# D added to the tokens' weights on ScalarE, half of the tile transposes in bf16, and eleven places for B's diagonals in a selective-scan layer

## The chip, the cores and the metric

The kernel runs on the 8 cores of one Trainium2 chip. Each core takes one of the four sequences and one half of the 4096 channels; the cores don't talk to each other. The metric is the device time of the slowest core in microseconds (us).

## The reference, cut to what matters

```python
xn = layernorm(x)                                   # x: (4, 2048, 4096)
xp = einsum('bld,rd->blr', xn, x_proj_w)            # 128 columns dt_in, 16 B, 16 C
dt = softplus(einsum('blr,dr->bld', dt_in, dt_proj_w) + dt_proj_b)
h  = exp(dt*A) * h + dt*B*xn                        # scan over 2048 tokens, 16 states per channel
y  = sum_n(h * C) + D * xn
logits = xn @ router_weight.T                       # 64 experts
w  = top-8 of softmax(logits), dense;  w_sum = sum(w)
out = x + y + xn * w_sum + w @ expert_bias
```

Since x is xn times the token's deviation plus its mean, the output holds a term xn * (w_sum + deviation), and D * xn beside it.

## The kernel before, in words

A core holds its channels on partitions and tokens along the free dimension. It works in 4 chunks (k) of 512 tokens (TB). Each chunk has 16 groups (g, of 128 channels, dc within the chunk), and each group 8 steps (j), one for each pair of the 16 states: 128 steps in a chunk, 512 in all (q). A name such as "step 124" means the step within the chunk.

One step is a pipeline over four engines.
- ScalarE (ACT) makes exp(dt*A) for the two states of the step (act_exp, line 682), with a ring of three buffers; before it, it copies the last state of the step three back (act_hst, line 667). The pair for step q waits until both scans of step q - 3 are done.
- TensorE (PE) multiplies dt*xn of the group with diagonal matrices that hold B (pe_b, line 459), so that PSUM holds dt*B*xn; it does so one step ahead and waits for the scans two steps back.
- VectorE (DVE) runs the two scans (line 808), 512 tokens each.
- GpSimd (POOL) multiplies the states with C (pool_c, line 890).
- PE adds the products of two steps back over the states into the PSUM tensor acc by identity matmuls (pe_s, line 488). The first pe_s of a group starts acc with the experts' bias (line 474) and adds D*xn by 8 matmul instructions with D on a diagonal of 64 (idd, lines 477 to 483), which wait for xnt.

Each group also has: the dt product (pe_dt, step 1) and softplus (act_dt, step 3); u = dt*xn on POOL (pool_u, step 2, line 877), its transpose on PE (pe_ut, step 4) and the copy of that (act_ut, step 6); f = xn * weight on POOL (pool_f, step 6, line 901), where the weight of a token, w_sum plus deviation, is broadcast from wsb; and at step 2 of the next group, between its two scans, DVE adds acc to f (dve_fin, line 815), and SyncE (SP) stores the result.

In chunks 0 to 2 the steps also carry the preparation of the next chunk's four tiles (r) of 128 tokens, each 27 steps (FS) after the one before. A tile's phase ph is the step less 27 times its number. At ph 0 to 7 DVE takes the statistics (line 754), from ph 10 ACT normalises the tile in place in four parts (act_norm, line 554), at ph 12, 14, ... 26 PE transposes a block of 512 channels, four transposes (pe_tr, line 390), at ph 14, 16, ... 28 ACT copies the block out as bf16 (act_ev, line 567; blocks 0 to 3 also as f32, line 572, which SP spills to memory), and at ph 15 to 30 PE projects it (pe_pj, line 410), two products a step. At ph 32 ACT copies the projections out (B goes to bnat), ph 33 to 41 make the top-8 weights; act_wt at ph 41 frees the single scratch bank that pe_dt and others fill in turn. SP writes the weights at ph 43 and loads them back, broadcast over partitions, as wsb at ph 44 of the last tile (sp_ws, line 265), which is step 125; they are wanted by the first pool_f of the next chunk.

At the end of a chunk B's diagonals are rewritten. They stand in bd, 8 places of 512 columns, one for each pair of states. In the last group of a chunk ACT writes the set of step j (act_diag, line 643, 8 instructions) at each step j, after the exponentials and after waiting for the product that last read this place:

```python
            if g % NDC == NDC - 1 and g + 1 < NG:
                act_diag(g // NDC + 1, j)
```

PE waits for set j in step j of the next chunk's first group. SP reloads C for the next chunk, one of 8 parts a step, each after the POOL product that last read it (sp_reload, line 276): in SP's order part 3 stands at step 125 and waits for POOL's product of step 123, and sp_ws stands behind it in the same step.

```python
            if q >= 2 and (q - 2) // NJ % NDC == NDC - 1 and (q - 2) // NJ + 1 < NG:
                sp_reload((q - 2) // NJ // NDC + 1, (q - 2) % NJ)
            for r, ph in slots(q):
                ...
                if ph == 44 and r % NTT == NTT - 1:
                    sp_ws(r // NTT)
```

The setup (before the first step) prepares the four tiles of chunk 0 with the same functions, the transposed blocks going through the four halves of be0 and be1, and with DVE copying every second block (dve_ev, line 783). Each engine executes its instructions strictly in the order of its program; the order is written out by hand in the five program functions.

Of the kernel before, what the change touches and what calls it, by code (L numbers as in the profile page):

```python
# [13 lines left out]
TB = 512  # L14
# [6 lines left out]
NQ = NG * NJ  # L21
LAG = 2
FS = 27
HT = TB // 2
# [50 lines left out]
def build_program():  # L75
# [6 lines left out]
    d_dvec = nc.dram_tensor("dvec", [128, NDC], F32, kind="ExternalInput")  # L82
# [15 lines left out]
    dvec = sb("dvec_sb", [128, NDC])  # L98
    idd = sb("idd", [128, NDC * 64])
# [5 lines left out]
    idi = sb("idi", [128, 128], I32)  # L105
    id64 = sb("id64", [128, 64])
    hst = sb("hst", [128, NDC * N])
    bd = sb("bd", [128, NJ * TB])
# [20 lines left out]
    wsb = sb("wsb", [128, 2 * HT])  # L129
    xp16 = sb("xp16", [128, 2 * TB], BF16)  # L130
# [37 lines left out]
    a_w, a_ml = sem("a_w"), sem("a_ml")  # L168
# [26 lines left out]

    def xpn_of(r):
        return xpn[:, (r & 1) * 224 : (r & 1) * 224 + 224]
# [7 lines left out]
    def diag_of(j, c):  # L205
        return bd[:, j * 512 + c * 128 : j * 512 + (c + 1) * 128]
# [52 lines left out]
    def sp_ws(k):  # L259
        SY.wait_ge(l_wr[0], 32 * (k + 1))  # L260
        SY.wait_ge(l_wr[1], 32 * (k + 1))
        if k >= 2:
            SY.wait_ge(g_f, (k - 1) * NDC)
# [15 lines left out]
    def sp_xn(g):  # L279
# [5 lines left out]
        if g >= 2:  # L285
            SY.wait_ge(g_u, g - 1)
            SY.wait_ge(p_s, (g - 2) * NJ + 1)
# [86 lines left out]
    def pe_tr(r, i):  # L374
# [14 lines left out]
        for m in range(4):  # L389
            ti = T.transpose(out[:, m * 128 : (m + 1) * 128],  # L390
                             xt_of(r)[:, (4 * i + m) * 128 : (4 * i + m + 1) * 128], idf[:])
# [51 lines left out]
    def pe_b(q):  # L443
# [13 lines left out]
        for c in range(NTT):  # L457
            for h in (0, 1):
                mi = T.matmul(be[q & 1][:, h * 512 + c * 128 : h * 512 + (c + 1) * 128],  # L459
                              half(uts, g & 1)[h * 64 : h * 64 + 64, c * 128 : (c + 1) * 128],  # L460
                              diag_of(j, c)[h * 64 : h * 64 + 64, :], start=True, stop=True)
        mi.then_inc(p_b, 1)

    def pe_s(q):
# [4 lines left out]
        if j == 0:  # L469
# [7 lines left out]
            T.wait_ge(l_xn[g & 1], 16 * (g // 2 + 1))  # L477
            for ch in (0, 1):
                for h in (0, 1):
                    T.matmul(acc[h * 64 : h * 64 + 64, ch * 512 : ch * 512 + HT],  # L480
                             idd[ch * 64 : ch * 64 + 64, dc * 64 : dc * 64 + 64],
                             half(xnt, g & 1)[ch * 64 : ch * 64 + 64, h * HT : (h + 1) * HT],
                             start=False, stop=False)
# [66 lines left out]
    def act_norm(r, p):  # L550
# [3 lines left out]
        A.activation(x1, x1, AF.Identity, bias=mo(r, 6), scale=mo(r, 5)).then_inc(a_n, 1)  # L554

    def act_ev(r, i):
# [10 lines left out]
        ai = A.activation(half(xn16, i & 1), src[:], AF.Copy, bias=0.0, scale=1.0)  # L567
# [69 lines left out]
    def act_diag(k, j):  # L637

        A.wait_ge(p_b, (k * NDC - 1) * NJ + j + 1)
        for c in range(NTT):  # L640
            for i in (0, 1):
                col = (k & 1) * 64 + c * N + 2 * j + i
                ai = A.activation(diag_of(j, c).rearrange("p (t n) -> p n t", n=2)[:, i, :], id64[:],  # L643
# [13 lines left out]
    def act_ut(g):  # L657
# [3 lines left out]
        A.activation(half(uts, g & 1), scr[:], AF.Copy, bias=0.0, scale=1.0).then_inc(a_scr, 1)  # L661

# [22 lines left out]
    def scalar_program():  # L685
# [33 lines left out]
        for q in range(NQ):  # L719
            g, j = divmod(q, NJ)  # L720
            act_exp(q)
            if j == 3 and g + 1 < NG:
                act_dt(g + 1)
            if j == 6 and g + 1 < NG:
                act_ut(g + 1)
            if g % NDC == NDC - 1 and g + 1 < NG:
                act_diag(g // NDC + 1, j)
# [50 lines left out]
    def dve_ev(r, i):  # L778
# [4 lines left out]
        vi = V.tensor_copy(half(xn16, i & 1), trb[i & 3])  # L783
# [34 lines left out]
    def vector_program():  # L818
        V.wait_ge(g_set, 1)
        V.tensor_scalar(idf[:], idi[:], 0, None, Op.is_equal)  # L820
        V.tensor_scalar(id64[0:64, :], idi[0:64, 0:64], 0, None, Op.is_equal)
# [8 lines left out]
        for dc in range(NDC):  # L830
            V.tensor_scalar(idd[:, dc * 64 : (dc + 1) * 64], id64[:], dvec[:, dc : dc + 1], None, Op.mult)
# [61 lines left out]
    def pool_f(g):  # L893

        k, dc = divmod(g, NDC)
        if dc == 0:
            G.wait_ge(l_ws[k & 1], 32 * (k // 2 + 1))
# [3 lines left out]
        G.tensor_tensor(pair(half(f1, g & 1)),  # L901
# [70 lines left out]
```

## Time and profile before

| | us |
|---|---|
| median of 3 runs | 1606.95 (1606.03 to 1607.95) |
| the profiled execution, device time | 1604.14 |
| its span, slowest core | 1602.6 |
| spans of the 8 cores | 1593.9 to 1602.6 |
| first output addition of DVE (line 815) | 147.43 |
| last one | 1598.50 |

The profile is of one execution on its slowest core; the rows further down come from it. The second table gives chunk 1 of this trace (from 503.66 to 885.25 us) cut at the output additions, which stand at step 2 of each group; the interval numbers are used below.

| interval | steps, from/to | us | | interval | steps | us |
|---|---|---|---|---|---|---|
| 1 | 2 to 10 | 23.41 | | 9 | 66 to 74 | 23.94 |
| 2 | 10 to 18 | 21.69 | | 10 | 74 to 82 | 23.79 |
| 3 | 18 to 26 | 23.74 | | 11 | 82 to 90 | 24.40 |
| 4 | 26 to 34 | 24.32 | | 12 | 90 to 98 | 23.25 |
| 5 | 34 to 42 | 23.19 | | 13 | 98 to 106 | 23.84 |
| 6 | 42 to 50 | 23.41 | | 14 | 106 to 114 | 23.16 |
| 7 | 50 to 58 | 24.96 | | 15 | 114 to 122 | 21.55 |
| 8 | 58 to 66 | 23.56 | | 16 | 122 to step 2 of the next chunk | 29.38 |

The columns of "busy" are the time in which an engine executed something; neighbouring instructions overlap a little at their ends, so the mean duration of one is longer than its share of a long run of them. A row of the chain of waits gives only the part of an instruction by which the chain advanced.

### The profile page before, as it was taken

The page shows a single profiled execution, that of the slowest core. Times are in us where ns is not written, and L with a number is a line of the kernel's source. Part 1 is how long each engine was busy: PE and PEld are TensorE (multiplying, and loading weights), DVE is VectorE, ACT ScalarE, POOL GpSimd, SP SyncE. Part 2 cuts the span into 40 slices and gives each one's busy share as a digit, 9 for nine tenths or more (in the row PEclk, how much of TensorE's full clock was granted, in tenths as well). Part 3 has the DMA queues.
Part 4 walks back from the last instruction along what each step waited for, and adds up shares of the span by engine and source line. Part 5 has one row for each costly group of instructions (what it writes and reads, how often), then busy time and mean ns, then how long its engine had stood idle before and what let it go on. Part 6 is the DMA issues. An engine that isn't in the chain of part 4 may idle for free.

```text
span 1602.6 us, 50532 instructions; the slowest of 8 cores (1593.9 to 1602.6 us)
## 1 busy us (share of the span) xinstructions
PE 1383.3 (86%) x18576; PEld 952.6 (59%) x18576; DVE 1386.8 (87%) x1369; ACT 1079.1 (67%) x2362; POOL 1365.7 (85%) x651
## 2 busy tenths in 40 slices
PE   0668989898988999989998898989898899989987
PEld 0446656565665666666665565656566566666664
DVE  4449898989888898989887989898988899999997
ACT  2556767677777867676768676767777765555563
POOL 1008988889897989888898898888989899999998
PEclk9779999999999999999999999999999999999999
DMA  7655222222233222322235232232122311111110
GB/s 253 157 138 178 67 82 61 88 61 81 68 114 110 68 88 54 95 64 85 61 91 126 55 78 71 65 85 54 35 68 60 115 38 41 42 41 42 41 35 15
DMA packets 124036, 126.90 MB, mean 79 GB/s; under 512 B 75346, under 2 KB 108754, under 8 KB 121554
## 3 DMA queue, kind: packets, MB, share of 16 engines
q1 hardware_dynamic: 123794, 123.66, 28.6%
q8 instruction: 153, 2.51, 0.7%
q14 instruction: 89, 0.73, 0.2%
HBM read 89.80 MB, written 33.82 MB: 77 GB/s over the span
## 4 chain that ended last, share of the span: by engine, by line
PE 45%; issue 17%; DVE 13%; ACT 12%; POOL 8%; DMA 3%; SPq 1%; DVEq 0%; POOLq 0%; ACTq 0%
PE be L459 17%; PE acc L488 16%; DVE ring L808 9%; POOL ring L890 6%; ACT ring L682 5%; PE scr L390 4%; PE fpj L410 3%; ACT bd L643 2%; DVE bns L754 2%; DMA xt_sb<-x 2%; PE acc L480 1%; PE scr L439 1%; POOL us L877 1%; ACT xt_sb L554 1%; ACT uts L661 1%
## 5 line engine op out<-in xcount | busy, mean ns | idle before, releaser
L808 DVE TENSOR_TENSOR_SCAN ring<-ring,hst,be 128x512 f32<-128x512 f32 x1024 | 1241.1, 1263 | 138.9 <-PE be L459 62.1
L890 POOL TENSOR_TENSOR ring<-ring,crep 128x1024 f32<-128x1024 f32 x512 | 1205.0, 2392 | 127.5 <-DVE ring L808 119.8
L682 ACT ACTIVATE ring<-dts,a_neg 128x512 f32<-128x512 f32 x1024 | 674.3, 711 | 51.1 <-DVE ring L808 51.1
L459 PE MATMUL be<-bd,uts 64*128 64x128 f32 x8192 | 601.9, 287 | 49.0 <-DVE ring L808 46.4
L459 PEld LDWEIGHTS be<-bd,uts 64*128 64x128 f32 x8192 | 505.8, 189 | 191.4 <-issue 190.2
L488 PE MATMUL acc<-ring,idf 64*64 64x256 f32 x8192 | 562.5, 390 | 37.3 <-POOL ring L890 30.8
L488 PEld LDWEIGHTS acc<-ring,idf 64*64 64x64 f32 x8192 | 279.2, 133 | 165.9 <-issue 56.2
L410 PE MATMUL fpj<-wcat,xn 128*128 128x224 bf16 x512 | 92.2, 275 | 38.0 <-ACT stg L572 34.2
L567 ACT ACTIVATE xn<-scr 128x512 bf16<-128x512 f32 x96 | 57.2, 596 | 94.0 <-PE fpj L410 82.9
L877 POOL TENSOR_TENSOR us<-dts,xnt 128x512 f32<-128x512 f32 x64 | 83.2, 1300 | 33.9 <-ACT dts L655 30.7
L667 ACT ACTIVATE hst<-ring 128x2 f32<-128x2 f32 x384 | 75.2, 196 | 42.2 <-DVE ring L808 42.0
L652 ACT ACTIVATE dts<-scr,bvec_sb 128x512 f32<-128x512 f32 x64 | 43.9, 685 | 82.6 <-PE scr L432 82.0
L661 ACT ACTIVATE uts<-scr 128x512 f32<-128x512 f32 x64 | 38.0, 594 | 89.5 <-PE scr L439 89.5
L410 PEld LDWEIGHTS fpj<-wcat,xn 128*128 128x128 bf16 x512 | 44.2, 102 | 80.3 <-issue 75.6
L390 PE MATMUL scr<-idf,xt_sb 128*128 128x128 f32 x384 | 62.1, 284 | 33.5 <-ACT dts L652 11.8
L754 DVE BATCH_NORM_STATS2 bns<-xt_sb 128x6 f32<-128x512 f32 x112 | 73.9, 670 | 17.7 <-DMA xt_sb<-x 17.7
L901 POOL TENSOR_TENSOR f<-wsb,xnp 128x512 f32<-128x512 f32 x64 | 83.4, 1303 | 0.0
L390 PEld LDWEIGHTS scr<-idf,xt_sb 128*128 128x128 f32 x384 | 40.3, 141 | 64.9 <-issue 64.9
L554 ACT ACTIVATE xt_sb<-xt_sb,mom 128x1024 f32<-128x1024 f32 x56 | 68.6, 1230 | 0.1
L643 ACT ACTIVATE bd<-id,bnat 128x64 f32<-128x64 f32 x192 | 48.4, 341 | 4.6 <-PE be L459 4.6
L815 DVE TENSOR_TENSOR f<-acc,f 128x512 f32<-128x512 f32 x64 | 43.0, 673 | 7.8 <-PE acc L488 7.0
L480 PE MATMUL acc<-xnt,idd 64*64 64x256 f32 x512 | 45.2, 426 | 0.0
(79 smaller groups left out, 485.9 us busy)
## 6 DMA issues: line engine op xcount, KB each, us to landing
xt_sb<-x SPq DMA_DIRECT2D x14, 2048.0 KB, 9.7
xns<-stg SPq DMA_DIRECT2D x128, 128.0 KB, 2.4
xnt<-xns SPq DMA_DIRECT2D x64, 256.0 KB, 3.3
crep<-bcs SPq DMA_DIRECT2D x32, 512.0 KB, 4.6
xnp<-xns SPq DMA_DIRECT2D x128, 128.0 KB, 3.3
out<-f SPq DMA_DIRECT2D x128, 128.0 KB, 2.5
ring<-wcat SPq DMA_DIRECT2D x4, 896.0 KB, 16.5
bd<-x SPq DMA_DIRECT2D x1, 2048.0 KB, 30.2
```

The lines of the kernel that those rows point to most:

```text
L390: ti = T.transpose(out[:, m * 128 : (m + 1) * 128], xt_of(r)[:, (4 * i + m) * 128 : (4 * i + m + 1) * 128], idf[:])
L410: mi = T.matmul(fpj[:, 0:224], half(xn16, i & 1)[:, m * 128 : (m + 1) * 128], wc3[:, dc, :], start=(dc == 0), stop=False, skip_group_check ...
L459: mi = T.matmul(be[q & 1][:, h * 512 + c * 128 : h * 512 + (c + 1) * 128], half(uts, g & 1)[h * 64 : h * 64 + 64, c * 128 : (c + 1) * 128] ...
L488: mi = T.matmul(acc[h * 64 : h * 64 + 64, ch * 512 : ch * 512 + HT], idf[ch * 64 : ch * 64 + 64, ch * 64 : ch * 64 + 64], half(hC[q % 5], ...
L554: A.activation(x1, x1, AF.Identity, bias=mo(r, 6), scale=mo(r, 5)).then_inc(a_n, 1)
L643: ai = A.activation(diag_of(j, c).rearrange("p (t n) -> p n t", n=2)[:, i, :], id64[:], AF.Copy, bias=0.0, scale=bnat[:, col : col + 1])
L682: A.activation(half(aE[q % 3], i), half(dts, g & 1), AF.Exp, bias=0.0, scale=a_neg[:, n : n + 1]).then_inc(a_ex, 1)
L754: vi = V.bn_stats(bns[:, m * 6 : m * 6 + 6], xt_of(r)[:, m * 512 : (m + 1) * 512])
L808: V.tensor_tensor_scan(half(hE[q % 3], i), half(aE[q % 3], i), be[q & 1].rearrange("p (t n) -> p n t", n=2)[:, i, :], hst[:, n : n + 1], O ...
L877: G.tensor_tensor(half(us, g & 1).rearrange("p (c h t) -> p h c t", c=NTT, h=2), half(dts, g & 1).rearrange("p (h c t) -> p h c t", c=NTT, ...
L890: G.tensor_tensor(hC[q % 5], hE[q % 3], crep[:, j * 1024 : (j + 1) * 1024], Op.mult).then_inc(g_c, 1)
L901: G.tensor_tensor(pair(half(f1, g & 1)), wsb[:, (k & 1) * HT : (k & 1) * HT + HT].unsqueeze(1).to_broadcast([128, 2, HT]), pair(half(xnp, ...
```

## The change

D goes another way: with the weight of a token w and D of a channel, f becomes (w + D) * xn. ACT forms w + D for a group, two activations of 256 columns with D as the bias (act_wd), into the single buffer wd1; POOL multiplies it with xn at step 0 of the group instead of step 6. The matmuls with idd go. Blocks 4 to 7 of each tile (the other core's channels, needed in bf16 only) are normalised into bf16 and transposed in bf16, into the first half of the bank. The diagonals rotate through 11 places, and ACT writes the sets at steps 114, 116, 118 and 121 to 125.

```diff
@@ constants
+NBD = 11
+DP = (114, 116, 118, 121, 122, 123, 124, 125)
@@ tensors (bd, dvec and its host side with D for each half of 64 channels; idd gone)
-    idd = sb("idd", [128, NDC * 64])
+    idb = sb("idb", [128, 128], BF16)
-    bd = sb("bd", [128, NJ * TB])
+    bd = sb("bd", [128, NBD * TB])
+    wd1 = sb("wd1", [128, TB])
@@ helpers
+    def x16_of(r, p):
+        return xt_of(r)[:, p * 1024 : p * 1024 + 512].bitcast(BF16)
+    def bank16(bank):
+        return bank[:, 0 : TB // 2].bitcast(BF16)
-    def diag_of(j, c):
-        return bd[:, j * 512 + c * 128 : j * 512 + (c + 1) * 128]
+    def diag_of(k, j, c):
+        at = (k * NJ + j) % NBD * 512 + c * 128
+        return bd[:, at : at + 128]
@@ sp_ws, sp_xn
-            SY.wait_ge(g_f, (k - 1) * NDC)
+            SY.wait_ge(a_wd, (k - 1) * NDC)
...
-            SY.wait_ge(p_s, (g - 2) * NJ + 1)
@@ pe_tr
-            ti = T.transpose(out[:, m * 128 : (m + 1) * 128],
-                             xt_of(r)[:, (4 * i + m) * 128 : (4 * i + m + 1) * 128], idf[:])
+            if i < 4:
+                ti = T.transpose(out[:, m * 128 : (m + 1) * 128],
+                                 xt_of(r)[:, (4 * i + m) * 128 : (4 * i + m + 1) * 128], idf[:])
+            else:
+                ti = T.transpose(bank16(out)[:, m * 128 : (m + 1) * 128],
+                                 x16_of(r, i // 2)[:, (4 * (i & 1) + m) * 128 : (4 * (i & 1) + m + 1) * 128],
+                                 idb[:])
@@ pe_s
-            T.wait_ge(l_xn[g & 1], 16 * (g // 2 + 1))
-            for ch in (0, 1):
-                for h in (0, 1):
-                    T.matmul(acc[h * 64 : h * 64 + 64, ch * 512 : ch * 512 + HT],
-                             idd[ch * 64 : ch * 64 + 64, dc * 64 : dc * 64 + 64],
-                             half(xnt, g & 1)[ch * 64 : ch * 64 + 64, h * HT : (h + 1) * HT],
-                             start=False, stop=False)
@@ act_norm, act_ev (dve_ev likewise)
-        A.activation(x1, x1, AF.Identity, bias=mo(r, 6), scale=mo(r, 5)).then_inc(a_n, 1)
+        x2 = x1 if p < 2 else x16_of(r, p)
+        A.activation(x2, x1, AF.Identity, bias=mo(r, 6), scale=mo(r, 5)).then_inc(a_n, 1)
...
-        ai = A.activation(half(xn16, i & 1), src[:], AF.Copy, bias=0.0, scale=1.0)
+        ai = A.activation(half(xn16, i & 1), src[:] if i < 4 else bank16(src), AF.Copy, bias=0.0, scale=1.0)
@@ act_diag
-        A.wait_ge(p_b, (k * NDC - 1) * NJ + j + 1)
+        A.wait_ge(a_xp, (k + 1) * NTT)
+        if j >= NBD - NJ:
+            A.wait_ge(p_b, (k * NDC - 1) * NJ + j - (NBD - NJ) + 1)
+        else:
+            A.wait_ge(p_b, (k - 1) * NDC * NJ)
@@ new on ScalarE
+    def act_wd(g):
+        k, dc = divmod(g, NDC)
+        if dc == 0:
+            A.wait_ge(l_ws[k & 1], 32 * (k // 2 + 1))
+        if g >= 1:
+            A.wait_ge(g_f, g)
+        for ch in (0, 1):
+            ai = A.activation(wd1[:, ch * HT : (ch + 1) * HT], wsb[:, (k & 1) * HT : (k & 1) * HT + HT],
+                              AF.Identity, bias=dvec[:, 2 * dc + ch : 2 * dc + ch + 1], scale=1.0)
+        ai.then_inc(a_wd, 1)
@@ scalar_program, loop over q
+            if q == 3:
+                act_wd(0)
             g, j = divmod(q, NJ)
             act_exp(q)
             if j == 3 and g + 1 < NG:
                 act_dt(g + 1)
+            if j == 4 and g + 1 < NG:
+                act_wd(g + 1)
             if j == 6 and g + 1 < NG:
                 act_ut(g + 1)
-            if g % NDC == NDC - 1 and g + 1 < NG:
-                act_diag(g // NDC + 1, j)
+            if g // NDC + 1 < NK:
+                for i in range(NJ):
+                    if g % NDC * NJ + j == DP[i]:
+                        act_diag(g // NDC + 1, i)
@@ vector_program
+        V.tensor_scalar(idb[:], idi[:], 0, None, Op.is_equal)
...
-        for dc in range(NDC):
-            V.tensor_scalar(idd[:, dc * 64 : (dc + 1) * 64], id64[:], dvec[:, dc : dc + 1], None, Op.mult)
@@ pool_f
-        if dc == 0:
-            G.wait_ge(l_ws[k & 1], 32 * (k // 2 + 1))
+        G.wait_ge(a_wd, g + 1)
...
-        G.tensor_tensor(pair(half(f1, g & 1)),
-                        wsb[:, (k & 1) * HT : (k & 1) * HT + HT].unsqueeze(1).to_broadcast([128, 2, HT]),
-                        pair(half(xnp, g & 1)), Op.mult).then_inc(g_f, 1)
+        G.tensor_tensor(half(f1, g & 1), wd1[:], half(xnp, g & 1), Op.mult).then_inc(g_f, 1)
@@ gpsimd_program, loop over q
-            if j == 6:
+            if j == 0:
                 pool_f(g)
```

## Rows read from the trace of the kernel before

**Rows 1.** The page, part 1: busy us, share of the span, instructions.

```profile
PE 1383.3 (86%) x18576; PEld 952.6 (59%) x18576; DVE 1386.8 (87%) x1369; ACT 1079.1 (67%) x2362; POOL 1365.7 (85%) x651
```


**Rows 2.** Windows: us, busy us (xcount) of PE, PEld, DVE, ACT, POOL; clock, DMA share, GB/s.

```profile
548.76:572.50 23.74, 22.85 (x306) 15.62 (x305) 19.98 (x18) 17.37 (x38) 21.94 (x11) 1.00 0.24 57
572.50:596.82 24.32, 22.44 (x308) 15.40 (x307) 23.89 (x28) 15.81 (x37) 22.13 (x11) 1.00 0.37 121
596.82:620.01 23.19, 20.27 (x266) 13.24 (x262) 20.98 (x23) 16.72 (x40) 20.25 (x11) 0.93 0.19 48
...
643.42:668.38 24.96, 24.01 (x321) 16.58 (x321) 22.15 (x23) 16.92 (x39) 22.17 (x11) 1.00 0.37 118
...
691.94:715.88 23.94, 21.60 (x288) 14.43 (x285) 19.93 (x19) 19.86 (x39) 21.53 (x11) 1.00 0.29 68
715.88:739.67 23.79, 22.90 (x308) 15.67 (x307) 20.48 (x20) 15.82 (x36) 21.16 (x11) 1.00 0.26 54
...
834.32:855.87 21.55, 18.88 (x273) 12.83 (x270) 20.64 (x24) 17.47 (x53) 21.28 (x11) 1.00 0.18 39
855.87:885.25 29.38, 23.39 (x290) 15.74 (x290) 21.17 (x20) 26.67 (x81) 22.41 (x11) 0.88 0.70 176
1235.72:1263.49 27.77, 22.58 (x288) 15.20 (x290) 19.99 (x18) 25.49 (x77) 21.80 (x11) 0.88 0.64 186
```


**Rows 3.** The same view of one group of the last chunk.

```profile
1325.46:1346.49 21.03, 18.96 (x274) 13.27 (x273) 19.85 (x18) 12.15 (x19) 21.03 (x11) 1.00 0.17 38
```


**Rows 4.** Chain of waits in a group of chunk 1: start us, us, what.

```profile
717.40 0.59 PE acc L480 x8
...
718.85 0.59 PE scr L390 x4
719.44 0.19 PE fpj L410 x2
719.63 1.09 PE be L459 x16
```


**Rows 5.** The same view of the setup.

```profile
6.96 24.71 DMA xt_sb<-x
...
97.90 0.85 PE be L390 x4
```


**Rows 6.** Groups by shape, whole run: busy us, mean ns, idle before and releasers.

```profile
L682 ACT ACTIVATE ring<-dts,a_neg 128x512 f32<-128x512 f32 x1024 | 674.3, 711 | 51.1 <-DVE ring L808 51.1
...
L901 POOL TENSOR_TENSOR f<-wsb,xnp 128x512 f32<-128x512 f32 x64 | 83.4, 1303 | 0.0
L877 POOL TENSOR_TENSOR us<-dts,xnt 128x512 f32<-128x512 f32 x64 | 83.2, 1300 | 33.9 <-ACT dts L655 30.7 <-DMA xnt<-xns 3.3
...
L390 PE MATMUL scr<-idf,xt_sb 128*128 128x128 f32 x384 | 62.1, 284 | 33.5 <-ACT dts L652 11.8 <-ACT bc L634 10.9 <-ACT uts L661 10.7
L567 ACT ACTIVATE xn<-scr 128x512 bf16<-128x512 f32 x96 | 57.2, 596 | 94.0 <-PE fpj L410 82.9 <-PE scr L390 11.1
...
L661 ACT ACTIVATE uts<-scr 128x512 f32<-128x512 f32 x64 | 38.0, 594 | 89.5 <-PE scr L439 89.5
```


**Rows 7.** Waits, whole run: us in total, times, longest.

```profile
DVE ring L808 <- ACT hst L667: 33.2, 36, 1.8
```


**Rows 8.** Timeline, end of chunk 0: start us, us, engine, line, operation, tiles.

```profile
481.90 2.35 POOL L890 TENSOR_TENSOR ring<-ring,crep 128x1024 f32<-128x1024 f32 x1 [1.16 <-DVE ring L808]
...
484.81 1.19 SPq L265 DMA_DIRECT2D wsb<-wss  x2
...
490.34 2.01 ACT L643 ACTIVATE bd<-id,bnat 128x64 f32<-128x64 f32 x8
```


**Rows 9.** Waits in the last interval of chunk 1: us in total, times, longest.

```profile
PE scr L432 <- ACT bc L634: 3.2, 1, 3.2
```


**Rows 10.** Timeline of PE, the same stretch.

```profile
857.99 2.08 PE L459 MATMUL be<-bd,uts 64*128 64x128 f32 x16
```


**Rows 11.** The tile wsb, its loads: time from issue to landing.

```profile
DMA to landing us min/median/max: 2.9/3.5/4.9
```

More of the change, by code:

```diff
@@ L81, in build_program @@
     d_alog = nc.dram_tensor("alog", [128, NDC * N], F32, kind="ExternalInput")
-    d_dvec = nc.dram_tensor("dvec", [128, NDC], F32, kind="ExternalInput")
+    d_dvec = nc.dram_tensor("dvec", [128, 2 * NDC], F32, kind="ExternalInput")
     d_bvec = nc.dram_tensor("bvec", [128, NDC], F32, kind="ExternalInput")
@@ L97, in build_program @@
     a_neg = sb("a_neg", [128, NDC * N])
-    dvec = sb("dvec_sb", [128, NDC])
-    idd = sb("idd", [128, NDC * 64])
+    dvec = sb("dvec_sb", [128, 2 * NDC])
     bvec = sb("bvec_sb", [128, NDC])
@@ L167, in build_program @@
     a_ev0, a_set, a_e1 = sem("a_ev0"), sem("a_set"), sem("a_e1")
-    a_w, a_ml = sem("a_w"), sem("a_ml")
+    a_w, a_ml, a_wd = sem("a_w"), sem("a_ml"), sem("a_wd")
     v_sc, v_fin, v_mx, v_w = sem("v_sc"), sem("v_fin"), sem("v_mx"), sem("v_w")
@@ L460, in pe_b @@
                               half(uts, g & 1)[h * 64 : h * 64 + 64, c * 128 : (c + 1) * 128],
-                              diag_of(j, c)[h * 64 : h * 64 + 64, :], start=True, stop=True)
+                              diag_of(k, j, c)[h * 64 : h * 64 + 64, :], start=True, stop=True)
         mi.then_inc(p_b, 1)
@@ L642, in act_diag @@
                 col = (k & 1) * 64 + c * N + 2 * j + i
-                ai = A.activation(diag_of(j, c).rearrange("p (t n) -> p n t", n=2)[:, i, :], id64[:],
+                ai = A.activation(diag_of(k, j, c).rearrange("p (t n) -> p n t", n=2)[:, i, :], id64[:],
                                   AF.Copy, bias=0.0, scale=bnat[:, col : col + 1])
@@ L782, in dve_ev @@
             V.wait_ge(p_pj, n - 1)
-        vi = V.tensor_copy(half(xn16, i & 1), trb[i & 3])
+        vi = V.tensor_copy(half(xn16, i & 1), trb[i & 3] if i < 4 else bank16(trb[i & 3]))
         if i < 4:
@@ L893, in pool_f @@
     def pool_f(g):
-        k, dc = divmod(g, NDC)
-        if dc == 0:
-            G.wait_ge(l_ws[k & 1], 32 * (k // 2 + 1))
+        G.wait_ge(a_wd, g + 1)
         if g >= 2:
@@ L955 @@
                 .reshape(NDC, 128, N).transpose(1, 0, 2).reshape(128, NDC * N)),
-            dvec=np.ascontiguousarray(
-                np.asarray(L0_attn_D, np.float32)[sl].reshape(NDC, 128).T),
+            dvec=np.ascontiguousarray(np.tile(
+                np.asarray(L0_attn_D, np.float32)[sl].reshape(2 * NDC, 64).T, (2, 1))),
             bvec=np.ascontiguousarray(
```

## The prediction

> **What bounds the kernel now.** I read the page's busy shares first. Vector (DVE), GpSimd (POOL) and TensorE (PE) are all busy for 85 to 87% of the span, ScalarE (ACT) for 67% [rows 1]. No engine is the bound by itself, so the share says nothing of what a saving is worth; that needs the stages. I then cut one chunk of 128 steps into its 16 groups, from one output addition (line 815) to the next, and asked for each engine's busy time in each [rows 2]. Eight rows stand there; the table of the sixteen interval lengths is in the section on time. The other eight repeat a pattern: intervals 1 (23.41 us, DVE busy 23.3), 8 (23.56, DVE 22.9) and 11 (24.40) are like 4; 2 (21.69) is like 15; 6 (23.41), 13 (23.84) and 14 (23.16) are like 3; 12 (23.25) is like 5. The two chunks beside this one have the same intervals within 1.7 us.
>
> Three kinds show. Where the next chunk's tiles are transposed (3, 9, 10 and their like) PE is busy for 21.6 to 22.9 us of 23.7 to 23.9, DVE for 19.9 to 20.5: PE limits, and the chain of waits in such a stretch is PE's own work end to end [rows 4]. Where DVE takes the eight statistics of a tile (interval 4 and its like) it is busy for 23.89 of 24.32 us: DVE limits. At the end of the chunk (16) stands one interval of 29.38 us with ACT at 26.67 us. The last chunk has no next tiles: there POOL is busy for all of 21.03 us [rows 3], and that is the floor under every group.
>
> **The change, part by part.** *D's product.* Eight matmul instructions per group leave PE: 0.59 us on the chain [rows 4]. The load wait for xnt in front of them goes too, and with it SP's wait for PE's sums; SP can only run earlier.
>
> *Bf16 transposes.* Four of a tile's eight blocks of four transposes change, 16 blocks per chunk, 48 in the chunks and 16 in the setup. An f32 block takes 0.59 us. No bf16 transpose is in the trace. The nearest rows are the projections, bf16, two loads and two products of 224 columns in 0.19 us [rows 4]: four would take at most 0.38, and at 128 of 224 columns 0.22. Bounds: no gain (0.59) and 0.22; I take 0.30, nearer to the row, so 0.29 saved per block. The reads of these blocks by ACT and the writes by its normalisation I leave as they are: ACT takes 594 and 596 ns for f32 and bf16 outputs of one shape [rows 6], so the output's type moves nothing; a faster bf16 read would only help.
>
> *The sum inside a chunk*, each interval stopped at the 21.03 floor. One for which PE limits gives back 0.6, plus 0.3 for each bf16 block in it. In the order of the intervals 1 to 16: 0 (DVE), 0.6, 1.5 (three blocks), 0 (DVE), 0.6, 1.2 (two), 0.6 (interval 7: half of its 1.2, since four statistics lie in it), 0 (DVE), 0.6, 1.8 (four), 0 (DVE), 0.6, 1.5 (three), 0.9 (one), 0.5 (then at the floor), and 16, the boundary, apart. Sum 10.4 us, three chunks **-31.2 us**. The last chunk gives nothing: POOL limits it, and PE's 0.59 falls into PE's idle time.
>
> *D on ACT.* Two activations of 256 columns per group. Exp at 512 columns with a pointer operand takes 711 ns, a plain copy 594 [rows 6]; the bounds for 256 columns are half of the copy, 0.3, and the whole 0.7, and I take 0.45 each, so 0.9 us per group, 58 us in all. It lies beside other work where ACT has slack: 19.86 us of 23.94 in its fullest inner interval [rows 2]. Behind it in ACT's queue is the exponential of step 5, for which DVE waits. ACT is not quite free: DVE waited 33.2 us in all for a state copy that ACT issued late [rows 7], because ACT had itself waited for a projection. I give **+2 us** for such coupling; the ends are 0 and 0.9 in each of 30 PE-limited intervals, +27. The new wait of these activations for POOL's previous product is met: POOL ends it about 3.6 us after the group's first scan pair (2.4 plus 1.3), and ACT comes to step 4 only after the second pair and an exponential pair, 3.8 us. In the last chunk ACT will wait some us there, but the exponentials of steps 2 to 4 are then made, so DVE is covered.
> The Trainium skill (ScalarE: Activation LUTs, What ACT_TABLE_LOAD costs) gives 280 ns plus 0.833 ns per column for an ACTIVATE with a pointer bias, an estimate of 0.49 us for each of the two.
>
> *POOL's product* moves from step 6 to step 0 and loses its broadcast. Broadcast or not, two such products of 512 columns cost the same (lines 901 and 877, 1303 and 1300 ns [rows 6]), so I cost the form at nothing and the place too: POOL's order has the same ten instructions. At the very start it stands behind the first product; POOL waits later for xnt there anyway.
>
> *Setup.* Sixteen small products on DVE go, under the wait of 24.71 us for the first tile [rows 5]: nothing. On the chain of the setup stand transposes of the later blocks at half clock (1.2 GHz), 0.85 us each [rows 5], three such and one of 0.55 in the last tile, and one or so per tile before. Halved, **-2 us** (0 to -4).
>
> *The boundary.* Now ACT writes all eight sets of diagonals in the last group: 2.01 us each [rows 8], back to back with the exponentials at 3.2 us per step, and PE stands 3.2 us at the next dt product for a copy that ACT makes late [rows 9], then runs its 16 matmuls in 2.08 us [rows 10] where they take 1.09 elsewhere, at half clock, granted 0.88 over the interval [rows 2, 4]. The three boundaries take 28.8, 29.4 and 27.8 us (the last two in [rows 2]), 7.6 us on average above the floor. With 11 places, three sets go out at steps 114 to 118, and five in 121 to 125; ACT then keeps its lead up to step 124 (an exponential pair is released by the scans of three steps back, two scan pairs of 2.4 us before it is needed, and takes 0.7 to its first half: about 4 us). A set waits for PE's use of a place two or three steps back, and for ACT's own copies of step 113: both met.
> But a new wait takes that place. At step 4 of a chunk's last group ACT must form the next chunk's weights plus D, and for this the weights' load has to have landed. SP issues it at its step 125, *behind* the reload that waits for POOL's product of step 123. In the trace that product ends at 484.25 and the load goes out at 484.81 to 486.00, [rows 8], and takes 3.5 us (2.9 to 4.9) to land [rows 11]. So from the end P of POOL's step 123: load landed at P + 4.7, two activations to P + 5.5, diagonals of step 124 (they stand behind in ACT's queue) to P + 7.4, half of the exponential of step 125 to P + 8.1. DVE has finished scan 124 near P and stands for some 8 us. POOL ends step 124 at P + 2.35 (its product takes that [rows 8]) and gets its next only after DVE's pair of 2.5 us, at P + 10.6: idle for 8.3. PE idles about as long, so it will come back at half clock, as it did after 3.2 us now, and lose some 2.3 us in two steps of 3.7 us instead of 2.6. I get 8.3 + 2.3 = 10.6 above the floor for 7.6 now: +3.0, three times, **+9 us** (each between -7.6, if the load came early, and +7).
>
> **Sum:** -31.2 - 2 + 9 + 2 = -22.2 us. The profiled execution took 1604.14 us, a span of 1602.6 and 1.5 around it; the median of the runs is 2.8 us more. 1606.95 - 22.2 = **1585 us**.
>
> **Rivals.**
> *Bf16 blocks no faster* (each limited by its weight load and start, not by columns). Then a chunk gives only D's part, 6.2 us, and the setup nothing: -18.6 + 9 + 2 = -7.6, 1599 us. For it: no bf16 transpose is in the trace, and each has its own load. Against it: the projections' loads and products, 0.095 us each with 224 columns, under the 0.148 of an f32 transpose with 128.
> The Trainium skill (TensorE: Matmul & The Clock Gate, Part 4: PE-mode transpose) reports some 275 ns for a bf16 transpose in a kernel, about what the f32 ones last here, 284 ns [rows 6]; taken as one cost for both types, the sum by it would be this case, 1599 us.
> *The boundary heals*: the weights' load lands in time after all, or ACT comes to it late enough. Then each boundary falls near the floor: -31.2 - 2 - 22.8 + 2 = -54, 1553 us. For it: five sets instead of eight in ACT's last group. Against: the order on SP, which no speed elsewhere changes.
> *Half of PE's gain is swallowed* in the inner intervals, since ACT waits for PE and DVE for ACT in turn, so that only one link shortens: -15.6 instead of -31.2, 1600 us. For it: the waits of [rows 7]; against it: the chain of [rows 4], in which ACT hardly stands.
> *Slower*: the two activations at step 4 come onto the path. It decides if ACT arrives at step 5's exponential with no lead left, where DVE waits for it in each PE-limited interval: with 0.2 us of waiting for POOL's product, 30 x 1.1 = +33 in place of +2, 1616 us. For it: DVE's waits for ACT now [rows 7]. Against: ACT idles 4 us even in its fullest inner interval.
>
> **How the numbers follow.** A measurement here tells 0.2% (3.2 us) from no change. Forecast 1585: 0.58. Bf16 no faster: 0.11. Healed boundary: 0.10. Half swallowed: 0.13. Slower: 0.08. The range leaves out the healed boundary and the slower case, 0.18 together, and takes the bounds of the block (0.22), the boundary (half its excess) and the two weak cases: 1562 to 1603. Faster takes the forecast, the healed case and most of the two weak ones: 0.84; same 0.08; slower 0.08.
>
> **What would show it.** Right: PE's bf16 blocks near 0.3 us on the chain; inner intervals of 22 to 23.2 where they were 23.8, unchanged ones of 24.3 with the statistics; the last chunk at 21.03; at each boundary a DVE gap of about 8 us that ends with an exponential of ACT, behind a wait of ACT for the load of wsb, and an interval near 32 us. Wrong: blocks of 0.59; no wait for wsb and a boundary below 26; DVE waiting at step 5 of every group for ACT; or last-chunk groups that are not 21.03.

## The result, and the profile after

The changed kernel takes 1610.98 us (median of 13 runs, 1606.72 to 1612.55), the kernel before in the same comparison 1606.94 us (13 runs). The ratio is 1.0021, 95% interval 1.0012 to 1.003: slower by a little, where I had forecast 1585 us and a range up to 1603. In a few executions of these kernels half of the chip's cores was granted a lower clock and the time was some per cent longer; the ratios and their intervals leave those out. The page of the changed kernel begins so:

```profile
span 1609.0 us, 49646 instructions; the slowest of 8 cores (1602.3 to 1609.0 us)
...
PE 1350.0 (84%) x18064; PEld 926.6 (58%) x18064; DVE 1378.0 (86%) x1354; ACT 1125.9 (70%) x2490; POOL 1368.2 (85%) x651
```

PE is busy for 33 us less than before, ACT for 47 us more, POOL as before within 3 us [rows 1]; the span is 6.4 us longer (the two profiled executions lie further apart than the medians, which differ by 4.0 us). So PE's work did go away, and the time did not. Cutting chunk 1 at the output additions again (line 846 now) gives the rows that answer to [rows 2] and [rows 3] (same columns; the last row is of the last chunk):

```profile
551.67:574.23 22.56, 21.67 (x298) 14.60 (x297) 19.99 (x19) 18.13 (x40) 21.29 (x12) 1.00 0.29 60
574.23:598.12 23.89, 21.75 (x300) 14.85 (x299) 23.78 (x28) 16.59 (x39) 22.41 (x11) 1.00 0.45 123
...
643.68:667.71 24.03, 22.83 (x313) 15.56 (x313) 22.15 (x23) 17.98 (x43) 22.37 (x12) 1.00 0.42 122
...
691.25:715.91 24.66, 21.17 (x280) 14.12 (x277) 19.92 (x19) 20.58 (x41) 21.24 (x11) 1.00 0.32 66
715.91:738.50 22.59, 21.70 (x302) 14.63 (x303) 20.47 (x19) 16.77 (x39) 21.23 (x11) 1.00 0.36 71
...
762.89:787.14 24.25, 20.87 (x264) 13.64 (x261) 20.17 (x22) 18.65 (x39) 20.47 (x11) 0.93 0.25 56
...
832.25:853.58 21.33, 18.52 (x265) 12.49 (x262) 20.46 (x24) 21.24 (x68) 20.74 (x10) 1.00 0.23 40
853.58:887.24 33.66, 21.53 (x282) 14.78 (x282) 20.96 (x21) 22.54 (x62) 22.39 (x12) 0.85 0.56 143
1331.28:1352.33 21.05, 18.71 (x266) 13.14 (x265) 19.72 (x19) 12.85 (x21) 21.05 (x11) 1.00 0.20 39
```

They are intervals 3, 4, 7, 9, 10, 12, 15 and 16, for 23.74, 24.32, 24.96, 23.94, 23.79, 23.25, 21.55 and 29.38 us before. The reader is to see four things. Where PE limited, 3 and 10 are shorter by 1.2 us. Interval 4 was to stay and lost 0.4, 15 lost 0.2. Intervals 9 and 12 grew, and 12 stands at a granted clock of 0.93. The boundary, 16, grew by 4.3 us, with DVE busy for 21 of 33.7 us. In chunks 0 and 2 interval 9 is longer still, at that same 0.93:

```profile
307.71:333.76 26.05, 22.55 (x280) 15.23 (x277) 19.91 (x19) 20.58 (x41) 21.23 (x11) 0.93 0.27 63
1071.88:1098.09 26.21, 22.71 (x280) 15.30 (x277) 19.91 (x19) 20.58 (x41) 21.25 (x11) 0.93 0.27 62
```

Over the whole trace, from one output addition to the next, the changes in us are: intervals 1 to 15 of the three chunks without 9 and 12, -20.8 (forecast -27.6); intervals 9 and 12, +10.8 (forecast -3.6); the three boundaries, 35.2, 33.7 and 34.2 for 28.8, 29.4 and 27.8, +17.1 (forecast +9); up to the first addition, -0.6 (forecast -2); the last chunk, -0.7 (forecast 0). The forecast had +2 more for D's activations on ACT, at no named place. The sum of what was measured, +5.8, is the shift of the last addition, 1598.50 to 1604.32.

The parts themselves cost nearly what was expected. On the chain a bf16 block of four takes 0.33 us, between a projection and a product that have not changed [rows 4]:

```profile
718.45 0.33 PE scr L404 x4
718.78 0.19 PE fpj L425 x2
718.97 1.09 PE be L474 x16
```

and by shape (columns as in [rows 6]) an activation with D takes 495 ns, a bf16 transpose 221 ns, POOL's product without the broadcast 1287, and one thing I had left out: DVE's copies of bf16 blocks in the setup take 424 ns, where its f32 ones take 667.

```profile
L929 POOL TENSOR_TENSOR f<-wd,xnp 128x512 f32<-128x512 f32 x64 | 82.4, 1287 | 0.0
...
L684 ACT ACTIVATE wd<-wsb,dvec_sb 128x256 f32<-128x256 f32 x128 | 57.2, 495 | 28.4 <-DMA wsb<-wss 28.4
...
L404 PE MATMUL scr<-idb,xt_sb 128*128 128x128 bf16 x192 | 18.9, 221 | 11.3 <-ACT dts L665 5.9 <-ACT uts L674 5.4
...
L814 DVE COPY xn<-be 128x512 bf16<-128x512 bf16 x8 | 3.4, 424 | 14.0 <-PE be L404 14.0
```

**The boundary.** In interval 16 of chunk 1 the waits are (us in total, times, longest):

```profile
DVE ring L839 <- ACT ring L707: 12.4, 3, 10.1
PE be L474 <- DVE ring L839: 11.3, 3, 10.4
POOL ring L920 <- DVE ring L839: 11.3, 3, 10.2
ACT wd L684 <- DMA wsb<-wss: 8.4, 1, 8.4
```

One wait of ACT for the load of wsb, 8.4 us, and then DVE, PE and POOL stand for 10 us each, all at once. The chain of waits through that place (start us, us, what) tells why the load was late:

```profile
856.15 2.39 POOL ring L920
...
859.02 5.87 DMA wss<-bc
...
865.00 0.49 SPq L276
...
865.54 2.75 DMA wsb<-wss
...
869.48 1.57 ACT bd L656 x7
...
871.34 0.62 ACT ring L707
```

POOL's product of step 122 ends, SP issues a reload and then the write of the weights to memory (wss), and this write of half a kilobyte takes 5.87 us to land. The load of wsb may only be issued after it, at 865.00, and takes 2.75 us more from the second issue. I had the load go out 0.56 us after POOL's product of step 123 [rows 8]; that product ended at 862.1, so it went out 2.9 us after it. In chunks 0 and 2 it went out 1.7 and 0.6 us after, and landed 5.1 and 6.4 us later, where I had it land 4.1 us later. Chunk 2 shows this other half of the delay:

```profile
1241.20 3.54 DMA wss<-bc
...
1245.40 5.85 DMA wsb<-wss
```

There the write had landed in 3.54 us and held up little, and the load took 5.85 us from its second issue. In the three chunks D's activations began 6.3 to 7.1 us after that product, where I had 4.7.

**Intervals 9 and 12.** In step 66 (and 93) PE transposes the weights of one tile and then the first block of the next through the same scratch bank. Between the two stand ACT's copies of the weights. Timeline of PE and of ACT in the changed kernel, interval 9 of chunk 2, and PE in the kernel before (chunk 1):

```profile
1074.06 0.35 PE L442 MATMUL scr<-idf,wdt 128*97 128x128 f32 x1
1076.42 1.08 PE L401 MATMUL scr<-idf,xt_sb 128*128 128x128 f32 x4 [2.01 <-ACT bc L643]
1077.42 2.08 PE L474 MATMUL be<-bd,uts 64*128 64x128 f32 x16
```

```profile
1073.71 1.32 ACT L707 ACTIVATE ring<-dts,a_neg 128x512 f32<-128x512 f32 x2
1074.94 0.89 ACT L684 ACTIVATE wd<-wsb,dvec_sb 128x256 f32<-128x256 f32 x2
1075.73 0.26 ACT L641 ACTIVATE wd<-scr 67x128 bf16<-67x128 f32 x1
1076.00 0.27 ACT L643 ACTIVATE bc<-scr 1x128 f32<-1x128 f32 x1
```

```profile
695.75 0.63 PE L390 MATMUL scr<-idf,xt_sb 128*128 128x128 f32 x4 [0.85 <-ACT bc L634]
```

D's two activations (0.89 us, line 684) stand in front of the copies (lines 641, 643), so PE waits 2.01 us where it waited 0.85. After this PE is granted its 1.2 GHz level: the 16 products of line 474 take 2.08 us, not 1.16. In interval 12 the activations stand three steps ahead of the copies (steps 92 and 95); ACT has no gap between them, and PE waits 2.20 us where it waited 1.38.

### The profile page after: what moved, and what is told of

Read it like the earlier page. It is cut to its first block, busy times and chain, and to the rows that moved or that the text cites. A ratio compares the mean times of both kernels' runs of the same rounds, so it can differ in the third digit from the quotient of the medians.

```text
span 1609.0 us, 49646 instructions; the slowest of 8 cores (1602.3 to 1609.0 us)
## 1 busy us (share of the span) xinstructions
PE 1350.0 (84%) x18064; PEld 926.6 (58%) x18064; DVE 1378.0 (86%) x1354; ACT 1125.9 (70%) x2490; POOL 1368.2 (85%) x651
## 4 chain that ended last, share of the span: by engine, by line
PE 39%; issue 18%; DVE 14%; ACT 13%; POOL 9%; DMA 5%; SPq 1%; DVEq 0%; ACTq 0%; POOLq 0%
PE be L474 16%; PE acc L496 15%; DVE ring L839 11%; POOL ring L920 8%; ACT ring L707 5%; PE fpj L425 3%; DVE bns L785 2%; PE scr L401 2%; DMA xt_sb<-x 2%; ACT dts L665 1%; ACT xt_sb L563 1%; PE scr L454 1%; ACT bd L656 1%; PE scr L404 1%; DMA wss<-bc 1%
## 5 line engine op out<-in xcount | busy, mean ns | idle before, releaser
L474 PEld LDWEIGHTS be<-bd,uts 64*128 64x128 f32 x8192 | 511.3, 191 | 226.2 <-issue 225.0
L496 PE MATMUL acc<-ring,idf 64*64 64x256 f32 x8192 | 568.2, 393 | 37.4 <-POOL ring L920 26.5
L496 PEld LDWEIGHTS acc<-ring,idf 64*64 64x64 f32 x8192 | 275.9, 133 | 170.8 <-issue 75.2
L576 ACT ACTIVATE xn<-scr 128x512 bf16<-128x512 f32 (+1 forms) x96 | 57.0, 594 | 67.8 <-PE fpj L425 50.4
L929 POOL TENSOR_TENSOR f<-wd,xnp 128x512 f32<-128x512 f32 x64 | 82.4, 1287 | 0.0
L684 ACT ACTIVATE wd<-wsb,dvec_sb 128x256 f32<-128x256 f32 x128 | 57.2, 495 | 28.4 <-DMA wsb<-wss 28.4
L563 ACT ACTIVATE xt_sb<-xt_sb,mom 128x1024 f32<-128x1024 f32 (+1 forms) x56 | 68.6, 1230 | 0.1
L401 PE MATMUL scr<-idf,xt_sb 128*128 128x128 f32 x192 | 31.9, 290 | 28.1 <-ACT bc L643 16.8
L454 PE MATMUL scr<-idf,us 128*128 128x128 f32 x256 | 42.0, 287 | 5.1 <-POOL us L907 3.3
## 6 DMA issues: line engine op xcount, KB each, us to landing
ring<-wcat SPq DMA_DIRECT2D x4, 896.0 KB, 16.8
```

What stands on the lines that cost most here:

```text
L496: mi = T.matmul(acc[h * 64 : h * 64 + 64, ch * 512 : ch * 512 + HT], idf[ch * 64 : ch * 64 + 64, ch * 64 : ch * 64 + 64], half(hC[q % 5], ...
L563: A.activation(x2, x1, AF.Identity, bias=mo(r, 6), scale=mo(r, 5)).then_inc(a_n, 1)
L929: G.tensor_tensor(half(f1, g & 1), wd1[:], half(xnp, g & 1), Op.mult).then_inc(g_f, 1)
```

## The experiments

Twelve kernels, each timed beside the kernel before, which took 1605.6 us beside e1 to e4, 1605.8 beside e5 to e8 and 1605.7 beside e9 to e12. Interval lengths are from the profiled run of each.

**e1: the wait for wsb taken away.** D's activations for the first group of a chunk move from step 124 to step 128.

```diff
+            if j == 0 and g and g % NDC == 0:
+                act_wd(g)
...
-            if j == 4 and g + 1 < NG:
+            if j == 4 and (g + 1) % NDC:
                 act_wd(g + 1)
```

> The changed kernel, with D's two activations for the first group of a chunk moved from step 124 to step 0 of the new chunk (after its exponentials); all else as changed. Theory W (ACT's wait for the load of wsb at step 124, 8.4 us in chunk 1, holds back the exponential of step 125 and is what lengthens the boundary): no wait of ACT for wsb stays above 1 us, DVE's gap of 10.1 us goes, each of the three boundary intervals falls from 34.3 us on average to 23 to 26, the run to 1578 to 1588 us. Rival P (the boundary is long for another reason, POOL's product at step 0 or the five sets of diagonals in ACT's last group): boundaries stay above 31, the run above 1600 us.

1580.42 us, ratio 0.9862 (0.9832 to 0.9892); the interval is wide by one execution at 1597.1, the other five lie between 1579.8 and 1581.2. The boundaries are 24.3, 24.3 and 23.1 us, 31 us less in all than in the changed kernel, and the run is 30.6 us less (29.2, if each median is set against its own runs of before). Interval 16 of chunk 1:

```profile
844.51:868.84 24.33, 20.07 (x282) 13.77 (x282) 20.97 (x21) 22.44 (x62) 22.41 (x12) 1.00 0.69 204
```

No boundary has a wait of ACT for wsb any more. Theory W is shown: this one wait is worth 10 us at each boundary. Intervals 9 and 12 stay long (26.0 to 27.3, and 24.3, 24.3, 22.7).

**e2: bf16 undone in the changed kernel** (all blocks by the f32 branch of pe_tr, act_norm in place, plain reads).

> The changed kernel with all tile transposes in f32 again. Theory A (bf16 blocks save 0.26 us each on PE, 0.33 for 0.59, and in the chunks most of it comes through): 48 blocks give 12 us, the run is 8 to 12 us longer than the changed kernel, the intervals with four bf16 blocks (22.6 us) go back to 23.2. Rival B (PE's gain is swallowed, since ACT's late exponentials end the waits there): less than 4 us.

1621.52 us, ratio 1.01 (1.0087 to 1.0113): 10.5 us longer than the changed kernel (11.9, each against its own runs of before). Theory A.

**e3: the 11 places alone, on the kernel before** (NBD, DP, diag_of, act_diag and its calls as in the change; nothing else).

> The kernel before with 11 places for the diagonals and the sets written at steps 114, 116, 118 and 121 to 125, nothing else. Theory W says that the 11 places by themselves shorten the boundary, and that the wait for wsb took this and more away: boundaries from 28.7 to 22 to 25 us, the run 10 to 20 us faster than before, 1587 to 1597. Rival P (the places bring nothing, ACT is as late with five sets): boundaries of 28 to 30, within 4 us of before.

1589.49 us, ratio 0.9905 (0.989 to 0.9919): 16.1 us faster. The boundaries fall from 28.8, 29.4 and 27.8 to 24.5, 24.1 and 22.9; chunk 1:

```profile
850.66:874.71 24.05, 20.56 (x290) 14.16 (x290) 20.96 (x21) 21.20 (x59) 22.32 (x12) 1.00 0.80 205
```

**e4: the bf16 transposes alone, on the kernel before.**

> The kernel before with blocks 4 to 7 of each tile transposed in bf16, nothing else. Theory A: 48 blocks by 0.26 us in the chunks and 1 to 2 us in the setup, so 8 to 13 us faster than before, 1594 to 1599. Rival B: less than 4 us faster.

1590.72 us, ratio 0.9908 (0.9896 to 0.9921): 14.9 us faster, a little over what Theory A allowed. Intervals 3 and 10 fall to 22.98 and 23.03; the boundaries, of which nothing was expected, fall by 0.9 to 1.5 us each, 3.4 in all. The intervals inside the chunks give 9.6 us together, and the time up to the first output addition is no shorter (148.0 us for 147.4).

**e8: places and bf16 together, D left on PE.**

> The kernel before with both the 11 places and the bf16 transposes, D still on TensorE. The two gave 16.1 and 14.9 us alone. If they add up, 1574 to 1577 us, so that D's move in the changed kernel costs over 30 us; if they overlap, 1580 or more.

1580.85 us, ratio 0.9844 (0.9831 to 0.9857), 25.0 us faster: neither branch quite. 6 of the 31 us overlap, and the traces show two places. The boundaries are as in e3 (24.5, 24.0 and 22.9), so that the 3.4 us which bf16 alone gave there are gone. And interval 12 is 23.3 us in all three chunks at a granted clock of 0.93; e3 had it at 21.9 and full clock three times, e4 once, the kernel before twice.

**e5: D's product left out, nothing in its place.**

```diff
-            T.wait_ge(l_xn[g & 1], 16 * (g // 2 + 1))
-            for ch in (0, 1):
-                for h in (0, 1):
-                    T.matmul(acc[...], idd[...], half(xnt, g & 1)[...], start=False, stop=False)
```

> The kernel before without D's product on TensorE: the term D times xn is left out of the output, and nothing is added on ScalarE. Theory S (D's removal by itself frees 0.6 us of PE per group, and what the changed kernel loses in intervals 9 and 12 comes from the activations on ACT): the inner intervals fall as forecast, 9 stays at 23.9 or less, 12 at 21.9, the run is 12 to 20 us faster than before. Rival G (PE, quicker by 0.6 us, only comes earlier to the same wait for the scratch bank, the wait grows and its clock falls to the 1.2 GHz level): intervals 9 and 12 grow here too, to 25 or more and to 24, and the run gains under 6 us.

1594.18 us, ratio 0.9927 (0.9915 to 0.9939): 11.6 us faster. Intervals 9 and 12 stay at 23.9 and 21.9. PE's wait in interval 9 does grow, from 0.85 to 1.21 us, since PE comes earlier, as Rival G has it; but the interval does not, and the clock stays full in all three chunks. So Theory S's mechanism held, and its size came out just under its range of 12 to 20. The trace shows why the size is small: an interval for which PE limits fell by 0.4 us, not 0.6, and 5, 9, 12 and 15 by 0.1 us or nothing, except that one interval 5 and one 12, both at 0.93 before, had full clock here.

**e6: the activations added, D's product kept.** act_wd at step 4 writes to a buffer that nobody reads, from a tensor of constants, and waits for nothing.

> The kernel before with two activations of 256 columns more per group on ACT at step 4, into a buffer that nobody reads; D's product stays on PE. Theory S: ACT frees the scratch bank 0.8 us later at step 68, PE waits there for 2 us instead of 0.85 and falls to the 1.2 GHz level, so interval 9 grows from 23.9 to 26 or so in each chunk, 12 from 21.9 to 23 to 24, and the run is 6 to 14 us slower than before. Rival G: the activations cost under 3 us.

1614.1 us, ratio 1.005 (1.0037 to 1.0064): 8.3 us slower. All of it and a little more (+9.5) is in the two named intervals, and the boundaries give 1.5 back: 12 is 24.2 to 24.3 in each chunk, and 9 is 26.25 in chunk 0 and 24.66 in the others. These two rows (chunks 0 and 1) differ in nothing but the clock:

```profile
313.58:339.83 26.25, 23.19 (x288) 15.30 (x285) 20.04 (x19) 20.58 (x41) 21.55 (x11) 0.93 0.27 62
697.61:722.27 24.66, 21.60 (x288) 14.43 (x285) 19.91 (x18) 20.59 (x41) 21.54 (x11) 1.00 0.27 66
```

So interval 9 has two prices. 0.7 us is ACT's delay. Another 1.6 us comes when PE, after its idle 1.6 us (the same in all three chunks; 2 had been expected), goes to the 1.2 GHz level. If e5 and e6 add up, D's move is worth -3.3 us away from the boundary.

**e7: e1 with D's activations at step 5**, behind the copies of step 68.

```diff
-            if j == 4 and (g + 1) % NDC:
+            if j == 5 and g + 1 < NG and (g + 1) % NDC:
```

> The kernel of e1 (changed kernel, the first group's two activations at step 0 of the new chunk) with the two activations of the other groups at step 5 instead of step 4, behind the copy that frees the scratch bank at step 68. Theory S: interval 9 goes back from 26.2 to 23 to 24, about 2.3 us less per chunk, 5 to 9 us in the run, 1572 to 1576 us. Rival G: no change within 3 us of e1.

1579.18 us, ratio 0.983 (0.9817 to 0.9843): 1.2 us less than e1, far under the 5 to 9 expected, and no more than the spread of either. The same two prices appear: PE's wait is 1.2 us in each chunk, and interval 9 is 23.87 at full clock and 25.25 and 25.32 at 0.93. Interval 12 keeps its wait of 2.20 us and is 24.2 to 24.3 at 0.93 in all three.

```profile
309.26:333.13 23.87, 21.17 (x280) 14.12 (x277) 19.92 (x19) 20.59 (x41) 21.25 (x11) 1.00 0.34 68
679.75:705.00 25.25, 22.55 (x280) 15.22 (x277) 19.91 (x19) 20.60 (x41) 21.26 (x11) 0.93 0.32 65
```

So a shorter wait did not suffice to keep the clock, and step 5 is still ahead of the copies of step 95.

**e9: e1 with the weights' copies one step earlier** (act_wt at phase 40, not 41).

> The kernel of e1 with ACT's copies of the tokens' weights (which free the scratch bank) one step earlier, at phase 40 of a tile instead of 41: at step 67, ahead of step 68's exponentials and D's activations. Theory S (PE's longer wait for this bank, 2.0 us instead of 0.85, and the 1.2 GHz level behind it, is what grew in intervals 9 and 12): interval 9 goes from 26.2 to 23 to 23.9, 12 from 24.3 to 22 to 23.3, some 4 us per chunk, the run from 1580 to 1567 to 1572 us. Rival H (the activations hold up the exponential of step 5 itself, the bank has nothing to do with it): no change within 3 us.

1581.52 us, ratio 0.9847 (0.9834 to 0.9861), as e1. The wait for this copy fell as Theory S wanted, from 16.8 to 7.9 us in the run, and interval 12 from 24.3 to 21.4 to 21.9. But interval 9 stayed at 26.3 and interval 6 grew from 22.7 or 23.0 to 25.1 and 24.7 in two chunks. The timeline of interval 9 of chunk 1 shows the link that took over:

```profile
685.11 0.27 ACT L641 ACTIVATE wd<-scr 67x128 bf16<-67x128 f32 x1 [1.98 <-PE scr L442]
...
693.42 0.63 PE L401 MATMUL scr<-idf,xt_sb 128*128 128x128 f32 x4 [2.16 <-ACT uts L674]
```

ACT now stands 1.98 us for PE's transpose before the copy, its exponentials come late, its copy of uts too, and PE waits 2.16 us for the same bank at the next hand-over, and falls to the lower level there. Theory S took one wait for the cause. What these rows suggest is a loop of PE and ACT through one bank, in which a stall taken out at one hand-over comes back at the next. Rival H's time came out, but its reason is not borne out by e12 below.

**e12: e9 with the activations at step 5.**

> The kernel of e9 with D's activations at step 5 (as in e7). If the bank's wait is gone in e9, the place of the activations no longer matters: within 2 us of e9. If they cost time otherwise, 3 us or more from it.

1580.83 us, ratio 0.9842 (0.9829 to 0.9856): within 1 us of e9, with the same intervals. With the copies early, the step at which D's activations stand no longer matters, and interval 9 stays at 26.3.

**e11: the copies earlier in the kernel before.**

> The kernel before with the copies that free the scratch bank at phase 40 instead of 41, nothing else. Theory S: in the kernel before PE's wait there was 0.85 to 1.4 us, so a little is to be had: interval 9 from 23.9 to 23.0 to 23.5, and at the boundary the wait of 3.2 us before the dt product; 3 to 9 us faster, 1597 to 1603. Rival H: within 2 us of before.

1606.58 us, ratio 1.0 (0.999 to 1.001): nothing. The boundaries fall by 1.6 to 2.2 us and interval 12 by 0.5 (1.5 in chunk 1), and 9, 6 and 15 give it back. PE's wait for this copy did fall, from 1.4 to 0.85 us in intervals 6 and 12. The gain that Theory S named is not there.

**e10: the load of wsb ahead of the reload** in SP's order, on the changed kernel.

```diff
                 if ph == 43:
                     sp_wr(r)
+                    if r % NTT == NTT - 1:
+                        sp_ws(r // NTT)
...
-                if ph == 44 and r % NTT == NTT - 1:
-                    sp_ws(r // NTT)
```

> The changed kernel with the load of the weights (wsb) ahead of C's reload of step 125 in SP's order. Theory L (the load goes out when the write of the weights to memory has landed, up to 5.9 us after its issue; the reload ahead of it holds it up little): each boundary within 1 us of the changed kernel's 33.7 to 35.2, the run within 3 us of 1611. Rival R, my forecast (it stands behind the reload, which waits for POOL's product of step 123): boundaries 2 us shorter or more, 1605 or less.

1605.88 us, 5.1 us less than the changed kernel (3.8, each against its own runs of before), ratio to before 1.0004 (0.9993 to 1.0014). The boundaries are 33.6, 32.7 and 31.1, shorter by 1.6, 0.9 and 3.1. Neither theory met its numbers: Theory L had allowed 1 us per boundary and 3 us in the run, Rival R had 2 us or more at each. SP at chunk 0's end:

```profile
478.83 0.64 SPq L267 DMA_DIRECT2D wss<-bc  x1
484.04 1.13 SPq L276 DMA_DIRECT2D wsb<-wss  x2
```

With nothing between them, the load still goes out 5.2 us after the write. In all three chunks it goes out as soon as the write has landed, 5.1, 4.3 and 4.0 us after its issue; this is Theory L's mechanism. The chain of waits at chunk 2's end:

```profile
1240.04 4.01 DMA wss<-bc
...
1244.72 2.67 DMA wsb<-wss
```

What the order changed is rather how long the load then takes: 3.1, 2.6 and 2.7 us from its second issue, where the changed kernel had 4.5, 2.8 and 5.9. No run separates this from chance, so the 1 to 3 us per boundary are not traced to one cause.

## Why the prediction was wrong

Two terms of the sum failed: +2 us for D's activations on ACT, where I looked at the exponential behind them and not at the copy that PE waits for, and +9 us for the boundaries, where the weights landed about 2 us later than I had. D's saving on PE was over-sized beside them. By the traces the change cost 5.8 us where the forecast had it save 22.2, 28 us apart: 14.4 in intervals 9 and 12 (+10.8 for -3.6), 8.1 at the boundaries (+17.1 for +9), 6.8 in the other intervals (-20.8 for -27.6), 1.4 in the setup, less 0.7 in the last chunk and the 2 that I had added for the coupling.

- *Blocks and activations.* Right in size: 0.33 for a forecast 0.30 us per block, 0.89 for 0.9 us per pair of activations. The Trainium skill (ScalarE: Activation LUTs, What ACT_TABLE_LOAD costs) gave an estimate of 0.49 us for each activation; the trace has 0.495, so it agrees. The Trainium skill's figure of some 275 ns for a bf16 transpose in one kernel (TensorE: Matmul & The Clock Gate, Part 4: PE-mode transpose) does not fit: 221 ns here against 290 for f32, and e2 and e4 show 10.5 and 14.9 us of gain. That rival fell.
- *PE's saving inside the chunk.* Alone, bf16 gave 14.9 us and D's removal 11.6, 26.5 together for a forecast of 33.2 with the setup. The bf16 total was right (14.6: 12.6 of my interior sum plus 2 for the setup), and in part by luck: e4's trace has 9.6 us inside the chunks, 3.4 at the boundaries, where I had none, and nothing in the setup. D's term, 18.6 of the same sum, was over-sized. I had called intervals 5, 9, 12 and 15 limited by PE as the others are; taking D off PE shortened none of them by more than 0.1 us at the same clock (e5). Part of it was swallowed as in the third rival.
- *The term for ACT's coupling, +2 us, is the step that failed inside the chunk.* I bounded it by the exponentials of step 5 and took the low end because ACT was idle for 4 us in its fullest interval. e6 measured +8.3. I had looked for the activations ahead of exponentials; the ones that hurt delay the copy that empties PE's only scratch bank, in steps 68 and 95. I had quoted this very wait, at the boundary [rows 9], and not asked where else it stands.
- *That a faster PE loses its clock* was named for the boundary only. In intervals 9 and 12 the lower level is worth 1.4 to 1.6 us each time (e6 and e7). Of these six intervals five had full clock before; in the changed kernel only one has, interval 9 of chunk 1.
- *The boundary* was the other failed step, in size: +9 us forecast, +17.1 measured. The mechanism was as forecast: ACT waits for wsb at step 124, a gap of DVE that ends with the exponential of step 125 (10.1 to 10.9 us, about 8 forecast), PE at its 1.2 GHz level behind it. Forecast 31.6 us, measured 33.7 to 35.2. What I had missed in chunks 0 and 1 is the write ahead of the load, by 1.1 and 2.3 us: I took the load's issue from a trace in which SP reached it 5.1 us after the write anyway, so the write's own landing was hidden there. In chunks 0 and 2 the load itself took 1.0 and 2.3 us more to land than I had. So the weights landed 6.2 to 7.0 us after POOL's product of step 123, not 4.7.
- *What the stall replaced.* I set the two boundaries against each other and got +3 each. e3 shows that the places bring 4.3 to 5.3 us per boundary (16.1 in all), and e1 that the wait costs 10. The two parts of one change met in one place; the forecast had the sign right and the sum of them half.
- The floor of the last chunk held: 21.05 us on average, with single groups from 20.7 to 21.3 [rows 3].

Put together from the kernel before: places and bf16 -25.0 (e8), D off PE and onto ACT -3.3 (e5, e6), the wait for wsb +29.2 to +30.6 (e1 to the changed kernel): +1 to +2 us, for a measured +4.0. The 2 to 3 us left over are of the size of the overlaps that e8 shows: e1, with D moved, is no faster than e8, without it, so that next to the other parts D's -3.3 is gone. The loss is accounted for as a whole; which hand-over of the bank drops the clock in which chunk is not: e6 and e7 show both levels for the same program and the same wait.

e7 has the lowest time, 1579.2 us (e1, e8 and e12 lie within 2 us of it), 1.7% under the kernel before: the whole change with the first group's activations moved by four steps, where the weights have long landed, and those of the other groups by one.

## What to carry to other kernels

When an operation moves to another engine, its data arrives there by that engine's place in the program, not by the old one's: look up every input's landing time anew, back through the write that feeds a load. Then look behind the insertion point in the queue for whatever another engine waits for, above all for releases of a buffer that has no second copy. Where several edits share one place, undo them one at a time; here two edits that were worth 25 us and a third that was worth 3 at most measured as a loss, because of one wait of ACT at each of three boundaries.

## What the runs showed of the hardware that I had not expected

- A write of 0.5 KB to memory took 5.87 us to land at 859 us, while C's reloads of 512 KB were under way; at the other boundaries of the changed kernel it took 4.3 and 3.5 us, and 4.0 to 5.1 in e10. The write and the load that depends on it took 9.3 to 10.1 us together in the changed kernel, and 7.3 to 8.8 in e10.
- An idle gap of 1.2 us in PE, in interval 9, left it at the 2.4 GHz level three times of three in e5, and in e7 once, with the 1.2 GHz level twice. One of 1.6 us left it at the 2.4 GHz level twice and at the 1.2 GHz level once (e6). At the lower level the 16 products took 2.08 us for 1.16, and the interval grew by 1.4 to 1.6 us.
- DVE copies of 128x512 to bf16 took 424 ns from bf16 in PSUM and 667 from f32; ACT's took 594 from either.
